# A GRU, attention and mixture-of-experts block: the reset gate computed from two parts of the state, and three stages reordered

### What is the reference?

```python
def cell(h, x):
    gi = x @ W_ih + b_ih
    gh = h @ W_hh + b_hh
    i_r, i_z, i_n = jnp.split(gi, 3, axis=-1)
    h_r, h_z, h_n = jnp.split(gh, 3, axis=-1)
    r = jax.nn.sigmoid(i_r + h_r)
    z = jax.nn.sigmoid(i_z + h_z)
    n = jnp.tanh(i_n + r * h_n)
    h_new = (1.0 - z) * n + z * h
    return (h_new, h_new)
...
    _, hs = jax.lax.scan(cell, initial_state, xs)
...
    q = jnp.einsum('blh,ph->blp', hidden_states, Wq)...
    k = jnp.einsum('blh,ph->blp', hidden_states, Wk)...
    v = jnp.einsum('blh,ph->blp', hidden_states, Wv)...
    q, k = apply_rope(q, k, pos, pos)
...
    s = jnp.where(qi >= ki, s, -jnp.inf)
    a = jax.nn.softmax(s, axis=-1)
    outs.append(jnp.einsum('bhqk,bhkd->bhqd', a, vb))
...
    return jnp.einsum('blp,hp->blh', out, Wo) + bo
...
    y = jax.lax.conv_general_dilated(x, w, window_strides=(1,), padding=[(K - 1, 0)], feature_group_count=D, ...)
    return y + b
...
    logits = xf @ router_w.T
    topk_vals, topk_idx = jax.lax.top_k(logits, TOP_K)
    topk_weights = jax.nn.softmax(topk_vals, axis=-1)
    gate = jax.nn.silu(jnp.einsum('nd,edf->enf', xf, w1))
    value = jnp.einsum('nd,edf->enf', xf, w2)
    expert_out = jnp.einsum('enf,efd->end', gate * value, w3)
...
    x = x + _L0_attn_ref(_L0_cond_ref(cond_2048, x, ...), ...)
    x = x + _L0_ffn_ref(_L0_cond2_ref(x, cond_2048[:, None, :], L0_cond2_b), ...)
    return x
```

### What was edited?

- Reset gate: the new state is half the kept part plus the fresh part. Each part is transposed by itself, and the reset gate's products are taken from the transposed kept part, with the weights halved once (`whh_half`), and from the transposed fresh part. The other two gates still use the transposed state, which is formed as before.
- The update gate has two banks in turn, so that its input products come with those of the others.
- Queries and keys of group 0 for the first half of the sequences are projected in full width after the recurrence, and no longer between the steps.
- Prologue: weights lie by gate, the recurrent ones come in two loads; the later inputs load without a wait, and the first weights after two steps.
- Group 0 and 1: two pieces of work of ScalarE and one of VectorE change places.
- Tail: the residual's second half is turned and copied later, the convolution's result is taken in five pieces of two sizes, and three of them are awaited before the experts start; one product that keeps TensorE busy is left out.

The diff, without the new semaphores, the rearranged views and the packing of the weights on the host:

```diff
...
 CHANNELS_FIRST = ((0, 0), (1, 0), (0, 1), (1, 1))
+Y_PIECES = ((0, 0, BH), (0, BH, BATCH), (1, 0, QB), (1, QB, BH), (1, BH, BATCH))
+Y_FIRST = 3
 X2_LAST = 4 * (GROUPS - 1)
...
 A_LOOPS = STEPS // 2
-A_HALF = A_LOOPS // 2
 A_SPLIT, A_SPLIT_2, A_SPLIT_END = 3, 9, A_LOOPS - 2
...
 SPLIT_COLS = SPLIT_STEP * SPLITS
-CHUNK = STEPS // A_HALF
 X_FIRST = 4
+R, N, Z = range(3)
 WARM = 18
 KEEP = 11
-KEEP_C = 5
+KEEP_C = 4
 ROT = 6
...
         prods = arena[:, 2 * qk_cols:4 * qk_cols].rearrange("p (u n c) -> p u n c", u=2, n=2)
-        conv_raw = w_gru[:, :, :, :, :].rearrange("p a k c g -> p (a k c g)")[:, 0:CH_GROUPS * STEPS]\
+        gru_room = turned[:, :, :, :].rearrange("p a r t -> p (a r t)")
+        keptT, freshT = (gru_room[:, n * CW:(n + 1) * CW] for n in range(2))
+        whh_half = gru_room[:, 2 * CW:(2 + KC * CB) * CW]
+        def by_batch(a):
+            return a.rearrange("p (k b) -> p k b", k=KC)
+        conv_raw = w_gru[:, :, :, :, :, :].rearrange("p a n k c g -> p (a n k c g)")[:, 0:CH_GROUPS * STEPS]\
             .rearrange("p (g t) -> p g t", g=CH_GROUPS)
...
             return w[:, V_AT + k * VW:V_AT + (k + 1) * VW]
-        gate_r, gate_z, update = ps_s[:, 0, 0:CW], ps_s[:, 1, 0:CW], ps_s[:, 1, CW:2 * CW]
+        gate_r = ps_s[:, 0, 0:CW]
         bias_n = bias16[:, :].rearrange("p (a n c) -> p a n c", a=2, n=2)[:, :, 0, :]
+        def bank_z(u):
+            return ps_s[:, 1, :] if u == 0 else ps_qk[:, 3, :]
+        def update(u):
+            return bank_z(u)[:, CW:2 * CW]
         def gate_n(u):
...
             sp.dma_start(wih, w_ih).then_inc(wih_loaded, 16)
-            sp.dma_start(whh, w_hh).then_inc(whh_loaded, 16)
-            sp.wait_ge(whh_loaded, 16)
+            sp.dma_start(whh[:, R], w_hh[:, R]).then_inc(whh_loaded[0], 16)
+            sp.dma_start(whh[:, N:Z + 1], w_hh[:, N:Z + 1]).then_inc(whh_loaded[1], 16)
             sp.dma_start(xT[:, :, X_FIRST:STEPS, :], x_t[:, :, X_FIRST:STEPS, :]).then_inc(x_loaded, 16)
+            sp.wait_ge(update_gates, 2)
             for part in range(2):
...
-            def add_input(bank, cols, w_cols, u):
+            def add_input(bank, cols, gate, u):
                 for k in range(KC):
                     for c in range(CB):
-                        mm = pe.matmul(bank[BATCH * c:BATCH * (c + 1), cols], x_now[:, u, k, :], wih[:, k, c, w_cols],
+                        mm = pe.matmul(bank[BATCH * c:BATCH * (c + 1), cols], x_now[:, u, k, :], wih[:, gate, k, c, :],
                                        start=False, stop=False, skip_group_check=True)
                 return mm
-            def add_state(bank, cols, w_cols, u):
+            def add_state(bank, cols, rows, w, last=True):
                 for k in range(KC):
                     for c in range(CB):
-                        mm = pe.matmul(bank[BATCH * c:BATCH * (c + 1), cols], stateT[:, 1 - u, k, :], whh[:, k, c, w_cols],
-                                       start=False, stop=(k == KC - 1), skip_group_check=True)
+                        mm = pe.matmul(bank[BATCH * c:BATCH * (c + 1), cols], rows[:, k, :], w[:, k, c, :],
+                                       start=False, stop=last and k == KC - 1, skip_group_check=True)
                 return mm
...
                 pe.matmul(gate_r, ones16[:, :], bias16[:, CW:2 * CW], start=True, stop=False, skip_group_check=True)
+                pe.matmul(bank_z(u)[:, 0:CW], ones16[:, :], bias16[:, 3 * CW:4 * CW], start=True, stop=False, skip_group_check=True)
                 pe.matmul(gate_n(u), ones16[:, :], bias_n, start=True, stop=False, skip_group_check=True)
                 pe.wait_ge(x_ready, t + 1)
-                add_input(ps_s[:, 0, :], slice(0, CW), slice(CW, 2 * CW), u)
-                add_input(ps_o[:, u, :], slice(0, CW), slice(0, CW), u)
+                add_input(ps_s[:, 0, :], slice(0, CW), R, u)
+                add_input(bank_z(u), slice(0, CW), Z, u)
+                add_input(ps_o[:, u, :], slice(0, CW), N, u).then_inc(x_projected, 1)
             def gru_state(t, u):
-                pe.wait_ge(fresh_ready, t + 1)
-                pe.matmul(gate_z, ones16[:, :], bias16[:, 3 * CW:4 * CW], start=True, stop=False, skip_group_check=True)
-                add_input(ps_s[:, 1, :], slice(0, CW), slice(2 * CW, 3 * CW), u).then_inc(x_projected, 1)
-                pe.wait_ge(whh_loaded, 16)
+                half = whh_half.rearrange("p (k c g) -> p k c g", k=KC, c=CB)
+                pe.wait_ge(half_ready, 1)
+                pe.wait_ge(kept_turned, t + 1)
+                add_state(ps_s[:, 0, :], slice(0, CW), by_batch(keptT), half, last=False)
+                pe.wait_ge(fresh_turned, t + 1)
+                add_state(ps_s[:, 0, :], slice(0, CW), by_batch(freshT), whh[:, R]).then_inc(reset_gates, 1)
+                pe.wait_ge(whh_loaded[1], 16)
                 pe.wait_ge(state_ready, t + 1)
-                add_state(ps_s[:, 0, :], slice(0, CW), slice(0, CW), u).then_inc(reset_gates, 1)
-                add_state(ps_o[:, u, :], slice(CW, 2 * CW), slice(CW, 2 * CW), u).then_inc(cand_gates, 1)
-                add_state(ps_s[:, 1, :], slice(0, CW), slice(2 * CW, 3 * CW), u).then_inc(update_gates, 1)
-            def project_chunk(chunk, pair):
-                steps = bass.ds(chunk * CHUNK, CHUNK)
-                pe.wait_ge(hs_saved, chunk * CHUNK + (CHUNK + 2))
-                for part in range(2):
-                    cols = slice(part * P, part * P + P)
-                    for k in range(KC):
-                        mm = three(ps_qk[:, 2 * pair + part, :].rearrange("p (b t) -> p b t", b=BH)[:, :, steps],
-                                   qk_w(w_hi, QK_AT, pair, k)[:, cols], qk_w(w_lo, QK_AT, pair, k)[:, cols],
-                                   hs_hi[:, k, 0:BH, steps], hs_lo[:, k, 0:BH, steps], k == 0, k == KC - 1)
+                add_state(ps_o[:, u, :], slice(CW, 2 * CW), stateT[:, 1 - u], whh[:, N]).then_inc(cand_gates, 1)
+                add_state(bank_z(u), slice(0, CW), stateT[:, 1 - u], whh[:, Z]).then_inc(update_gates, 1)
+            def project_part(pair, part):
+                cols = slice(part * P, part * P + P)
+                for k in range(KC):
+                    mm = three(ps_qk[:, 2 * pair + part, :],
+                               qk_w(w_hi, QK_AT, pair, k)[:, cols], qk_w(w_lo, QK_AT, pair, k)[:, cols],
+                               hs_hi[:, k, 0:BH, :], hs_lo[:, k, 0:BH, :], k == 0, k == KC - 1)
                 return mm
...
             pe.wait_ge(wih_loaded, 16)
-            with pe.Fori(0, A_HALF) as i:
+            with pe.Fori(0, A_LOOPS) as i:
                 for u in range(2):
...
             pe.wait_ge(w_split, -(-QK_COLS // SPLIT_STEP))
-            with pe.Fori(0, A_HALF - 2) as i:
-                for u in range(2):
-                    gru_inputs(i * 2 + (STEPS // 2 + u), u)
-                    project_chunk(i, u)
-                    gru_state(i * 2 + (STEPS // 2 + u), u)
-            for t in range(STEPS - 4, STEPS):
-                gru_inputs(t, t % 2)
-                if STEPS - 3 <= t <= STEPS - 2:
-                    project_chunk(A_HALF - 2, t - (STEPS - 3))
-                gru_state(t, t % 2)
             pe.wait_ge(reset_ready, STEPS + 1)
             keep_clock(KEEP, ps_s[:, 0, :])
+            pe.wait_ge(hs_saved, STEPS + 2)
+            pe.wait_ge(fresh_ready, STEPS + 1)
             for pair in range(2):
-                project_chunk(A_HALF - 1, pair).then_inc(qk_projected, 1)
+                for part in range(2):
+                    mm = project_part(pair, part)
+                mm.then_inc(qk_projected, 1)
             def project_qk(j, half):
...
             pe.wait_ge(x2_updated, X2_LAST + 2)
-            turn_residual(0)
+            turn_residual(0, range(TILES))
             pe.wait_ge(conv_bd_dve, 1)
...
             pe.wait_ge(x2_updated, X2_LAST + 4)
-            turn_residual(1).then_inc(residual_turned, 1)
+            turn_residual(1, range(TILES_H)).then_inc(residual_turned, 1)
             convolve(1)
+            turn_residual(1, range(TILES_H, TILES)).then_inc(residual_turned, 1)
             pe.wait_ge(y_turned, 2)
...
             def route_tokens():
-                pe.wait_ge(y_split, 2 * KC)
+                pe.wait_ge(y_split, len(Y_PIECES))
                 for tile in range(TILES):
...
                         pe.wait_ge(residual_ready, 1)
-                        pe.wait_ge(y_split, 2 * KC - 1)
+                        pe.wait_ge(y_split, Y_FIRST)
                     expand(n, e)
...
                         route_tokens()
-                        pe.wait_ge(residual_ready, 2)
                     if not (first and e < 2):
                         pe.wait_ge(hidden_split, n * EXPERTS + (e - 1))
+                        if first and e == 2:
+                            pe.wait_ge(residual_ready, 2)
                         if not (first and e < 6):
...
```

(102 more changed lines are left out.)

### What does the profiler show before the change?

The page is one execution under the profiler, slowest core; times in us unless marked ns, Lnnn a source line. Parts: engine busy times, 40 slices in busy tenths (PEclk is TensorE's granted clock), DMA queues, the critical chain, the costliest instruction groups (busy, mean ns, idle before and its releaser), DMA issues.

```text
span 403.7 us, 16101 instructions
## 1 busy us (share of the span) xinstructions
PE 385.3 (95%) x6714; PEld 276.3 (68%) x6714; DVE 292.8 (73%) x646; ACT 237.4 (59%) x442; POOL 233.1 (58%) x181
## 2 busy tenths in 40 slices
PE   8888899989979999999999999999999989999996
PEld 4666778875636567666666665665667677888884
DVE  1555544446889969869868878688678976987886
ACT  2346656637688487386586586585677553344332
POOL 9435666664866549949759769669999500000000
PEclk9999999999999999999999999999999998999999
DMA  5960000002010100200301201100000000000000
GB/s 203 427 239 0 2 2 0 0 5 106 2 54 2 54 0 0 104 0 0 104 0 43 60 0 52 52 0 26 26 2 4 0 3 2 2 26 15 14 26 26
DMA packets 5993, 16.98 MB, mean 42 GB/s; under 512 B 976, under 2 KB 2512, under 8 KB 5584
## 3 DMA queue, kind: packets, MB, share of 16 engines
q1 hardware_dynamic: 5408, 16.32, 11.3%
q10 hardware_dynamic: 560, 0.30, 0.3%
HBM read 15.57 MB, written 1.05 MB: 41 GB/s over the span
## 4 chain that ended last, share of the span: by engine, by line
PE 75%; DVE 11%; ACT 5%; issue 3%; POOL 3%; DMA 2%; DVEq 0%; ACTq 0%
PE ps_qk L378 10%; PE ps_qk L379 9%; PE ps_qk L380 9%; PE ps_s L503 6%; PE ps_o L519 5%; PE ps_s L389 4%; PE ps_s L396 4%; PE ps_s L378 4%; PE ps_s L379 4%; PE ps_s L380 4%; PE ps_o L380 3%; PE ps_o L379 3%; PE ps_o L378 3%; ACT k_bd L736 2%; PE ps_o L396 2%
## 5 line engine op out<-in xcount | busy, mean ns | idle before, releaser
L1244 POOL TENSOR_TENSOR arena<-arena 128x1024 f32<-128x1024 f32 x32 | 75.5, 2363 | 46.8 <-DVE arena L932 46.8
L736 ACT COPY k_bd<-arena 32x1024 f32<-32x1024 f32 x64 | 66.8, 1044 | 3.9 <-POOL arena L1244 2.9
L928 DVE TENSOR_TENSOR arena<-ps_qk,tab 128x1024 f32<-128x1024 f32 x32 | 38.8, 1214 | 26.8 <-PE ps_qk L380 26.8
L378 PE MATMUL ps_qk<-hs_hi,w_lo 128*128 128x512 f16 (+2 forms) x184 | 53.6, 315 | 1.9 <-DVE arena L932 1.9
L760 ACT COPY p_bd<-turned 32x512 f32<-32x512 f32 x64 | 39.4, 616 | 25.7 <-DVE turned L961 24.8
L379 PE MATMUL ps_qk<-hs_lo,w_hi 128*128 128x512 f16 (+2 forms) x184 | 53.4, 314 | 0.0
L380 PE MATMUL ps_qk<-hs_hi,w_hi 128*128 128x512 f16 (+2 forms) x184 | 53.4, 314 | 0.0
L378 PE MATMUL ps_s<-o_hi,w_lo 128*128 (+1 forms) x128 | 35.7, 279 | 2.2 <-DVE o_lo L1062 2.2
L379 PE MATMUL ps_s<-o_lo,w_hi 128*128 (+1 forms) x128 | 35.7, 279 | 0.0
L380 PE MATMUL ps_s<-o_hi,w_hi 128*128 (+1 forms) x128 | 35.6, 278 | 0.0
L378 PE MATMUL ps_o<-w_hi,hs_lo 128*128 128x256 f16 x128 | 34.9, 273 | 0.2 <-ACT v_s L753 0.2
(11 more groups left out here) (150 smaller groups left out, 1009.1 us busy)
## 6 DMA issues: line engine op xcount, KB each, us to landing
raw_qk<-w_qk_dram SPq DMA_DIRECT2D x6, 512.0 KB, 3.3
arena<-w_first_dram SPq DMA_DIRECT2D x1, 2520.0 KB, 11.7
arena<-w_first_dram SPq DMA_DIRECT2D x1, 2100.0 KB, 16.1
raw_v<-w_v_dram SPq DMA_DIRECT2D x7, 256.0 KB, 2.6
raw_o<-w_o_dram SPq DMA_DIRECT2D x7, 256.0 KB, 2.6
w_gru<-w_conv_dram SPq DMA_DIRECT2D x1, 1024.0 KB, 5.4
xT<-x_t_dram SPq DMA_DIRECT2D x1, 896.0 KB, 4.8
w_gru<-w_ih_dram SPq DMA_DIRECT2D x1, 768.0 KB, 4.8
```

The costliest lines, as they stand in the source:

```text
L378: pe.matmul(ps, a_lo, b_hi, start=first, stop=False)
L736: last = nc.scalar.copy(k_bd[rows, :, half * BH:(half + 1) * BH, h, :], k_s[rows, :, half * BH:(half + 1) * BH, :])
L928: nc.vector.tensor_tensor(into[:, 0].rearrange("p a b t -> p (a b) t"), src.rearrange("p a b t -> p (a b) t"), over(cos, 2 * BH), ALU.mult)
L1244: nc.gpsimd.tensor_tensor(into, both[:, 0], both[:, 1], ALU.add).then_inc(qk_rotated, 1)
```

### How long did it take before?

| what | value |
|---|---|
| median of 3 runs | 404.36 us (404.17 to 404.87) |
| profiled execution, its own time | 405.47 us |
| its span in the profile | 403.7 us |
| granted TensorE clock, mean | 0.994 |
| TensorE busy | 385.3 us (95%) |
| VectorE, ScalarE, GpSimd busy | 292.8, 237.4, 233.1 us |

### What did the forecast say?

Bound by the recurrence's loop from step to step, then by TensorE: 404.4 - 5.5 (steps) + 4.5 (projection) + 0.1 (prologue) - 0.5 (group 0) - 1.5 (tail) = 401.5 us, range 399.0 to 404.6.

### Did it help?

Run time went up by 0.55%.

| kernel | median us | runs | ratio, 95% interval |
|---|---|---|---|
| before | 404.87 (404.17 to 407.51) | 9 | |
| changed | 407.40 (407.16 to 408.31) | 9 | 1.0055 (1.0032 to 1.0077) |

What follows compares the result with a forecast made beforehand.

Steps and rivals of the forecast that it cites:

- The projection: Ahead of the first scores: seven eighths of a 5.2 us full-width pass, hidden before, now stand in series, +4.5 us.
- A step: Recurrence: reset gate starts 0.26 us sooner, state 0.13 us later, 0.3 us given back; step 2.40 to 2.44 us, 5.5 less.
- The start: Prologue: one more group of products in the first step and the state's load behind the inputs' load, about +0.1 us.
- the eight more products of a step: Recurrence: the eight more TensorE products per step fit in its waiting time.
- Groups 0 and 1: Group 0: reordering on ScalarE and VectorE gives perhaps 0.5 us.
- The tail: Tail: one of two residual copies (1.93 us together) leaves the path, first needed pieces are shorter: -1.5 us.
- The way to a slower kernel: Whole kernel: transposes leave a step 0.05 us gain, projection costs 4.5 us, tail gives nothing: 406.9 us; slower given 0.14.

### Why was the prediction wrong: the gain of a step was sized at four times its worth, and the start was hardly looked at?

**The main cause.** The kernel is 2.5 us slower because two costs stand against small gains. The projection of queries and keys, formerly hidden between the steps, now stands ahead of the first scores: that stretch is 4.2 us longer, and with this part of the change alone the kernel took 408.35 us, 3.4 us more than before. The first candidate sum comes 3.7 us later. Against that the 31 steps give 1.85 us, groups 0 and 1 give 0.75 us and the tail 3.4 us. Of the 1.85 us, 0.7 us came with the projection's move as well (80.56 us for the 31 steps before, 79.86 with it alone), so the new reset gate gave only some 1.2 us where 5.5 were forecast.

**The projection (forecast +4.5 us): right.** Seven eighths of a full-width pass of 5.2 us are 4.5 us, and 4.2 were measured. TensorE had no room behind it: in the run with this part alone the first scores came 4.0 us later behind the last candidate sum, and that was still there 30 us later (fourth mask +3.2 us, after the 0.8 us gained before). What the prediction left out is 0.7 us that the steps gain: the kernel before has three steps of 3.01, 2.67 and 2.65 us among its 2.58, and with this part alone they are gone.

**A step (forecast 0.18 us less, 5.5 in all; measured 0.05): mis-sized.** The prediction named the right path: the candidate sum ends last, not the reset gate. It weighed 0.13 us for the extra transpose ahead of the state against 0.3 us that the candidate's products save by no longer standing behind the reset gate's; no row gave the 0.3. The traces have 0.16 us (fresh part to transposed state 0.52, then 0.68 us) and 0.22 us (transposed state to the first candidate product 0.61, then 0.39 us). With 0.01 us lost ahead of the fresh part, 0.05 us are left of 0.17: an ordinary step went from 2.58 to 2.53 us. The forecast also set out from 2.60 us, the mean of all steps, which the three longer ones raise. Behind the first candidate product come 0.58 us until the sum, in both kernels. The reset gate's path did get 0.36 us shorter (2.26, then 1.90 us from the candidate sum to the next reset activation), but before the change both paths ended together, as the kernel before shows:

```profile
62.69 0.26 ACT L698 ACTIVATE cand<-cand 128x64 f32<-128x64 f32 x1 [0.17 <-DVE cand L899]
...
63.05 0.22 DVE L907 SCALAR_TENSOR_TENSOR fresh<-ps_s,cand 128x64 f32<-128x64 f32 x1 [0.25 <-ACT cand L698]
...
64.18 0.43 PE L396 MATMUL ps_o<-w_gru,stateT 128*32 128x64 f32 x16
...
64.44 0.22 ACT L694 ACTIVATE reset<-ps_s 128x64 f32<-128x64 f32 x1 [0.44 <-PE ps_s L396]
64.76 0.22 DVE L896 SCALAR_TENSOR_TENSOR cand<-reset,ps_o 128x64 f32<-128x64 f32 x1 [0.95 <-ACT reset L694]
```

The profile names ScalarE as the releaser at 64.76. VectorE follows a ScalarE result by 0.10 us (62.69 + 0.26 + 0.10 = 63.05), and 64.44 + 0.22 + 0.10 is 64.76; but so is 64.18 + 0.58. Shortening only the reset gate's path could therefore gain nothing; the 0.05 us come from the candidate's. That this path sets the step after the change is shown by the run in which VectorE formed the state ahead of the fresh part's transpose: the state came 0.13 us sooner behind the fresh part, the reset activation 0.14 us later behind the last candidate sum, and a step took 2.40 instead of 2.53 us, the kernel 403.15 us.

**The start (forecast +0.1 us; measured +3.7): missed.** The forecast priced one more group of products and the state's place behind the first inputs, but not the 896 KB load that now runs beside them without a wait. The state landed 8.5 us after its issue at 1.84 us, where it had taken 6.6 us from 1.19, and the activation that takes it came 2.5 us later (the kernel before, then the changed one):

```profile
7.82 0.26 ACT L686 ACTIVATE state<-state 128x64 f32<-128x64 f32 x1 [1.12 <-DMA state<-h_dram]
...
10.36 0.26 ACT L706 ACTIVATE state<-state 128x64 f32<-128x64 f32 x1 [3.55 <-DMA state<-h_dram]
```

With the wait put back alone it came at 8.29 us: 2.1 of the 2.5 us are that load's. The other 0.5 us are put down to the state's place behind the first inputs, which was not run together with the wait. TensorE idled for 2.5 us, and its granted clock was then 0.50 from 10.8 to 14 us, the level of 1.2 GHz. From the state's activation to the first candidate sum it took 3.43 us at that level and 2.18 us at 1.00 in the run with the wait, so the clock cost 1.25 us more. The Trainium skill, "DMA: Bandwidth & Descriptors", section "Queues, rings and completion order", says that each DMA engine takes the issuers' rings in turn, packet by packet, and takes up the work of one ring in order. The landings agree on the order: with the state's load put first on ScalarE's queue, the state landed 6.0 us after its issue and the first inputs 8.3. The turns by packet are seen in no run here.

Behind this cost lay another one of the same size. With the wait put back, the first candidate sum came at 10.47 us, but TensorE stopped for 2.1 us in the middle of the second step and then ran at the clock of 0.50, so the kernel took 407.28 us. The prediction let the eight more products of a step pass at no cost, because they fit in TensorE's waiting time. They do, but they make the loop body longer: its first pass now goes beyond the 219th product record, where TensorE stopped, while that of the kernel before ends at the 216th. What lies there is taken to be the border of a block of the program whose instructions were not loaded yet; the traces do not name the block. In the changed kernel, TensorE reached the place at 15.9 us instead of 12.7 us and did not stop. With a longer program prefix a block was loaded at 7.2 us already, the stop was gone and the kernel took 404.03 us: both costs together are 3.4 us. The Trainium skill, "Runtime: NRT & Kernel Launch", section "Instruction fetch mechanics", says that instructions are refilled in blocks of 16 KiB and that the cost of crossing a block is "mostly hidden". The packets on the instruction queue here have 0.02 MB, which agrees, but the stops took 2.1 us and 0.7 us in two of the runs.

**Groups 0 and 1 (forecast -0.5 us; measured -0.75): about right.** This is read from the two traces; the reordering was not run by itself. The projection is not its cause: with that part alone this stretch took the 217.36 us of the kernel before.

**The tail (forecast -1.5 us; measured -3.4): mis-sized, to the good.** The forecast counted the shorter chain, which is what remains, 1.4 us, up to the first combination of experts; it was not run alone. It left out the clock, although the window of that stage showed 0.91 before. TensorE had stood idle from 331.5 to 333.7 us and did the experts' first products at 0.50. With ten more products that keep it busy, and nothing else, the kernel before took 404.38 us, 1.2 us less than its own 405.54 us in the same comparison, and the stretch to the first combination was 1.7 us shorter. This gain is that of the profiled execution: the same tail kept the clock at 1.00 in another trace (the projection moved alone), and then the stretch took 20.59 us with no product added.

**The way to a slower kernel that the prediction named** had the step's gain fall to 1.6 us with the whole projection paid, which is what these two terms did (1.85 and 4.2 us). But it added that the tail gives nothing and that the start costs 0.1 us; both were wrong by more than 3 us, in opposite directions, so that its 406.9 us came near the measured 407.40 by luck.

**Left open:** what the second bank of the update gate is worth, and which of the reorderings in groups 0 and 1 gave the 0.75 us. Neither was tried alone.

### What carries over to other kernels?

Where two paths meet at one wait, work out when each of them would have allowed it, from its own rows. The profile names one releaser, and shortening its path buys no more than the distance to the other one: 0.36 us less on the reset gate's path bought nothing here.

A piece of work that is taken out of idle time and put behind it costs its whole length where the next stage is full, as here (4.2 us, with 0.7 us back in the steps). Compare that with the gain per step times the number of steps before moving it.

At the start of a program, look at loads, at the clock after the wait for them, and at the place in the program that TensorE reaches: each can hide the next, so that taking one away shows no gain (407.28 us) and taking two shows all of it (404.03 us).

### What did the runs show of the hardware?

- TensorE can stop within a straight run of products, where it waits for nothing that the profile shows. In two kernels it stopped after the same 219 product records, for 2.1 us while loads had been running until 12.7 us and for 0.7 us where they had ended near 10 us; moving that place in the program took the stop away. In the kernel before it stopped for 0.42 us just after entering its second loop. In the first two it went on 2.5 to 2.7 us after a packet on the instruction queue was seen (12.3 to 14.77 and 12.2 to 14.96 us), but a packet near 12.3 us is there too in the run without the stop. That the load traffic makes the longer wait was not tried by itself.
- From the first product of a group of 8 to the instruction on VectorE that waits for it took 0.58 us at a granted clock of 1.00, and 0.84 us at 0.50 (12.95 to 13.79 in the changed kernel); to the one on ScalarE it took 0.48 to 0.50 us (63.96 to 64.44, and 63.50 to 64.00).
- Idle times of TensorE of 2.1 to 2.5 us were followed by a granted clock of 0.50 for about 3 us, at 331, at 8.3 and at 12.7 us in three kernels, while in the kernel with the state's load first it idled for 1.9 us and kept 1.00. The length of the idle time does not tell when the clock falls: with the state formed ahead of the fresh part's transpose, TensorE idled for 3.1 us, worked for 1 us at 1.00 and only then had 0.50, from 12.3 to 15.6 us. The Trainium skill, "TensorE: Matmul & The Clock Gate", section "Part 1: The HAM clock gate", has the same two levels of 1.2 and 2.4 GHz.
